# A conv, diffusion and group-norm kernel: a PSUM quarter emptied ahead of D, norm constants first, statistics over pairs, and a sum of diffusivities made by two DMAs

## What was changed

Five things. ScalarE's `sobel_square(1, 1, 0)` stands in front of `d_of(0)`. VectorE makes the batch-norm constants ahead of the first sums of x, and the load of `mats` goes from ScalarE's queue to SyncE's, behind x. A Newton step of the reciprocal square root takes three operations instead of four. For tile 1 the sum `coef[2] = coef[4] + coef[5]`, from which D and A0 are made, is no longer a VectorE operation: a plain DMA copies one part and a DMA that adds puts the other onto it. The second norm's statistics run over two images in one instruction (its two sets of results, of even and odd elements, belong to the two images), the aggregation goes, and the halves are combined by the small matmuls, which are now two for each sum.

```diff
--- before.py
+++ after.py
@@ -124,10 +124,10 @@
         rs_y = sb("rs_y", [128, NORMS])
         rs_t = sb("rs_t", [128, NORMS])
         wred = sb("wred", [128, 8])
-        stats = sb("stats", [128, BT, 2, 6])
-        mv = sb("mv", [128, TILES, BT, 2])
+        stats = sb("stats", [128, TILES, 2, BT, 3])
         minus1 = sb("minus1", [128, 1])
-        gn2 = sb("gn2", [128, TILES, 6, BT])
+        gn2 = sb("gn2", [128, TILES, 5, BT])
+        spreads = sb("spreads", [128, TILES, 2, BT])
         psum = ctx.enter_context(nc.psum_tensor("psum", [128, SLOTS, HALF], f32))
 
 
@@ -217,6 +217,7 @@
         outw_ready = sem("outw_ready")
         sobel_m_ready, dense_m_ready = sem("sobel_m_ready"), sem("dense_m_ready")
         u_ready, y_ready, sb_ready, d_ready = (sem(n) for n in ("u_ready", "y_ready", "sb_ready", "d_ready"))
+        row_part, column_part, sb_begun, sb_added = (sem(n) for n in ("row_part", "column_part", "sb_begun", "sb_added"))
         shifted_ready, a0_ready = sem("shifted_ready"), sem("a0_ready")
         source_ready, source_scaled = sem("source_ready"), sem("source_scaled")
         product, ring_free = sem("product"), sem("ring_free")
@@ -267,6 +268,7 @@
         def _(sp):
             for h in range(2):
                 sp.dma_start(half(x_in[0], h), x_nat[0][:, :, h * HALF:(h + 1) * HALF]).then_inc((x_loaded[0], x_loaded0b)[h], 16)
+            sp.dma_start(mats[:, :, :].rearrange("p m n -> p (m n)"), matrices).then_inc(mats_in, 16)
             for q in range(2):
                 sp.dma_start(taps_at[q][:, 0:4 * 6 * W], wide_taps[q]).then_inc(taps_in[q], 16)
             sp.dma_start(x_in[1], x_nat[1]).then_inc(x_loaded[1], 16)
@@ -279,6 +281,8 @@
             for i, col in enumerate(out_cols):
                 for k in range(2):
                     sp.dma_start(outp[64 * k:64 * k + 64, i:i + 1], col).then_inc(outp_in, 16)
+            sp.wait_ge(row_part, 2)
+            sp.dma_start(coef[:, 1, 2, :], coef[:, 1, 4, :]).then_inc(sb_begun, 16)
             for t in range(TILES):
 
                 if kept(STEPS - 1, t):
@@ -327,6 +331,9 @@
             pool.dma_start(e0[:, 0:N - C], minus_g[:, C:N], accum_op=ALU.add).then_inc(e_full, 16)
             pool.dma_start(e0[:, N - C:N], minus_g[:, 0:C], accum_op=ALU.add).then_inc(e_full, 16)
             other_channels(0)
+            pool.wait_ge(sb_begun, 16)
+            pool.wait_ge(column_part, 2)
+            pool.dma_start(coef[:, 1, 2, :], coef[:, 1, 5, :], accum_op=ALU.add).then_inc(sb_added, 16)
             first_source(0)
             other_rows(1)
             other_channels(1)
@@ -436,7 +443,10 @@
 
             def d_of(t):
 
-                act.wait_ge(sb_ready, t + 1)
+                if t:
+                    act.wait_ge(sb_added, 16)
+                else:
+                    act.wait_ge(sb_ready, 1)
                 copy(coef[:, t, 0, :], coef[:, t, 2, :], bias=1.0).then_inc(d_ready, 1)
 
             def a0_of(t):
@@ -454,7 +464,6 @@
 
 
             act.dma_start(bn[:, :, :].rearrange("p k n -> p (k n)"), norms).then_inc(bn_in, 16)
-            act.dma_start(mats[:, :, :].rearrange("p m n -> p (m n)"), matrices).then_inc(mats_in, 16)
             nc.scalar.preload_act_table_set("natural_log_exp_and_others")
             rsqrt_first(128, NORMS)
             act.wait_ge(ones_ready, 1)
@@ -494,8 +503,8 @@
             copy(minus_g, gN[0], scale=-1.0).then_inc(minus_ready, 1)
             sobel_square(1, 0, 0)
             sobel_square(1, 0, 1)
+            sobel_square(1, 1, 0)
             d_of(0)
-            sobel_square(1, 1, 0)
             sobel_square(1, 1, 1)
             wait_reader(act, "gx_1_0")
             wait_reader(act, "gx_1_1")
@@ -652,12 +661,11 @@
                 dve.wait_ge(rs_given, asked[0])
                 y, v, a = rs_y[0:p, 0:n], rs_in[0:p, 0:n], rs_t[0:p, 0:n]
                 then(V.tensor_tensor(a, y, y, ALU.mult))
-                then(V.tensor_tensor(a, a, v, ALU.mult))
-                then(V.tensor_scalar(a, a, -0.5, 1.5, ALU.mult, ALU.add))
+                then(stt(a, a, -0.5, v, ALU.mult, ALU.mult))
                 if wide:
                     y, a = (v.unsqueeze(2).broadcast_to([p, n, 2]) for v in (y, a))
                     dst = dst.rearrange("p (n e) -> p n e", e=2)
-                then(V.tensor_tensor(dst, y, a, ALU.mult))
+                then(stt(dst, a, 1.5, y, ALU.add, ALU.mult))
 
             def over_w(ap32):
 
@@ -725,14 +733,10 @@
             dve.wait_ge(bn_in, 16)
             gamma, beta, mean, var = (bn[:, i, :] for i in range(4))
             ask_rsqrt(V.tensor_scalar(rs_in[:, :], var, BN_EPS, None, ALU.add))
-            sum_x(0, 0)
-            sum_x(0, 1)
             rsqrt(128, NORMS, var)
             then(V.tensor_tensor(gamma, gamma, var, ALU.mult))
             V.tensor_scalar(scales[:, :, :].rearrange("p v g -> p (v g)"), gamma[:, 0:2 * CG], DT, None, ALU.mult)\
                 .then_inc(scales_ready, 1)
-            mean_of(0)
-            centre(0)
             then(V.tensor_tensor(mean, mean, gamma, ALU.mult))
             then(V.tensor_tensor(beta, beta, mean, ALU.subtract))
             then(V.tensor_scalar(shift[:, :], beta[:, 2 * CG:], DT, None, ALU.mult))
@@ -741,6 +745,10 @@
             signal(V.tensor_copy(shift_hi[32:33, :], shift[32:33, :]), shift_hi_ready, 1)
             V.tensor_tensor(shift_rows[32:33, :], shift[32:33, :], shift_hi[32:33, :].bitcast(f32), ALU.subtract)\
                 .then_inc(shift_ready, 1)
+            sum_x(0, 0)
+            sum_x(0, 1)
+            mean_of(0)
+            centre(0)
             sum_squares(0)
             sum_x(1, 0)
             ask_scale(0)
@@ -807,16 +815,19 @@
 
             def across_rows(t):
 
-                then(stt(coef[:, t, 4, :], coef[:, t, 1, :], S, coef[:, t, 3, :], ALU.add, ALU.mult))
+                dve.wait_ge(newton_ready, t + 1)
+                stt(coef[:, t, 4, :], coef[:, t, 1, :], S, coef[:, t, 3, :], ALU.add, ALU.mult).then_inc(row_part, 1)
 
             def across_columns(t):
 
                 if t:
                     wait_job(dve, "cv_1_3")
-                then(stt(coef[:, t, 5, :], coef[:, t, 0, :], S, coef[:, t, 3, :], ALU.add, ALU.mult))
+                stt(coef[:, t, 5, :], coef[:, t, 0, :], S, coef[:, t, 3, :], ALU.add, ALU.mult).then_inc(column_part, 1)
 
             def both_diffusivities(t):
 
+                dve.wait_ge(row_part, t + 1)
+                dve.wait_ge(column_part, t + 1)
                 signal(V.tensor_tensor(coef[:, t, 2, :], coef[:, t, 4, :], coef[:, t, 5, :], ALU.add), sb_ready, t + 1)
 
             def taken_out(t):
@@ -907,27 +920,27 @@
                                           half(coef[:, t, 0, :], h), ALU.add), f"tx_{t}_{h}")
                     wait_reader(dve, f"tx_{t}_{h}")
                     x1 = half(coef[:, t, 2, :], h).rearrange("p (j h b) -> p j h b", b=BT, h=H)
-                    for b in range(BT):
-                        ins = V.bn_stats(stats[:, b, h, :], x1[:, :, :, b])
-                then(ins)
-                for b in range(BT):
-                    ins = V.bn_aggr(mv[:, t, b, :], stats[:, b, :, :].rearrange("p a s -> p (a s)"))
-                signal(ins, mv_ready, t + 1)
+                    for b in range(0, BT, 2):
+                        V.bn_stats(stats[:, t, h, b:b + 2, :].rearrange("p b s -> p (b s)"), x1[:, :, :, b:b + 2])\
+                            .then_inc(mv_ready, 1)
 
             def spread(t):
 
-                wait_job(dve, f"mean2_{t}")
-                frees(V.tensor_copy(gn2[:, t, 0, :], slot_ap(f"mean2_{t}")[:, 0:BT]), f"mean2_{t}")
-                wait_reader(dve, f"mean2_{t}")
-                then(V.tensor_tensor(gn2[:, t, 1, :], mv[:, t, :, 0], gn2[:, t, 0, :], ALU.subtract))
-                then(V.tensor_tensor(gn2[:, t, 1, :], gn2[:, t, 1, :], gn2[:, t, 1, :], ALU.mult))
-                signal(V.tensor_tensor(gn2[:, t, 2, :], mv[:, t, :, 1], gn2[:, t, 1, :], ALU.add), q_ready, t + 1)
+                name = f"mean2_{t}"
+                wait_job(dve, name)
+                both = slot_ap(name)[:, 0:BT].unsqueeze(1).broadcast_to([128, 2, BT])
+                d = spreads[:, t, :, :]
+                then(stt(d, both, -0.5, stats[:, t, :, :, 1], ALU.mult, ALU.add))
+                then(V.tensor_tensor(d, d, d, ALU.mult))
+                signal(stt(d, stats[:, t, :, :, 2], 1.0 / (HALF // BT), d, ALU.mult, ALU.add), q_ready, t + 1)
+                frees(V.tensor_scalar(gn2[:, t, 0, :], slot_ap(name)[:, 0:BT], 0.5, None, ALU.mult), name)
 
             def second_norm(t):
 
                 wait_job(dve, f"var2_{t}")
                 rsqrt(128, BT, gn2[:, t, 3, :],
-                      V.tensor_scalar(rs_in[:, 0:BT], slot_ap(f"var2_{t}")[:, 0:BT], GN2_EPS, None, ALU.add))
+                      V.tensor_scalar(rs_in[:, 0:BT], slot_ap(f"var2_{t}")[:, 0:BT], 0.5, GN2_EPS, ALU.mult, ALU.add))
+                wait_reader(dve, f"mean2_{t}")
                 leave(f"var2_{t}")
```

(9 more changed lines are left out.)

## The computation

```python
x = x + _L0(_gn(x), ...)                    # group norm, then a diffusion block
x = x + relu(conv3x3(_gn(x), alpha * ternary(W)) + b)

# _L0, with s0 = _gn(x); K, DT, LAM2 = 5, 0.2, 4.0
g  = relu(bn(dwconv3x3(s0, wg)));  g1 = relu(bn(dwconv3x3(s0, wg1)))
gy, gx = sobel(s0)
Dx = 1 / (gy*gy/LAM2 + 1);  Dy = 1 / (gx*gx/LAM2 + 1)
ux = 0.5 * (roll(g, 1, axis=2) - roll(g, -1, axis=2))
vy = 0.5 * (roll(g1, 1, axis=3) - roll(g1, -1, axis=3))
Ax, Ay, Bx, By, E = g*DT, g1*DT, Dx*DT, Dy*DT, (ux + vy)*DT
D = 1 / (1 + 2*Bx + 2*By)
for _ in range(5):
    prev = h
    h = D*((1 - 2*Bx - 2*By)*h0 - 2*E*h + (2*Bx - Ax)*roll(h, 1, axis=2) + (2*Bx + Ax)*roll(h, -1, axis=2)
           + (2*By - Ay)*roll(h, 1, axis=3) + (2*By + Ay)*roll(h, -1, axis=3))
    h = h + D*2*DT*s0
    h0 = prev
return relu(bn(h))
```

## The kernel as it stood

| what | value |
| --- | --- |
| time, median of 3 (lowest to highest) | 296.47 us (295.97 to 297.54) |
| time of the profiled execution | 296.63 us |
| its span | 294.8 us |
| TensorE busy (matmuls) | 243.9 us (83%) |
| VectorE busy | 257.1 us (87%) |
| ScalarE busy | 130.0 us (44%) |
| mean granted clock of TensorE | 0.935 |
| chain that ended last: VectorE, TensorE | 60%, 25% of the span |

### Its profile

The page is one execution under the profiler, slowest core; times in us unless marked ns, Lnnn a source line. Parts: engine busy times, 40 slices in busy tenths (PEclk is TensorE's granted clock), DMA queues, the critical chain, the costliest instruction groups (busy, mean ns, idle before and its releaser), DMA issues.

```text
span 294.8 us, 5208 instructions
## 1 busy us (share of the span) xinstructions
PE 243.9 (83%) x2256; PEld 218.5 (74%) x2256; DVE 257.1 (87%) x221; ACT 130.0 (44%) x202; POOL 15.9 (5%) x35
## 2 busy tenths in 40 slices
PE   0127999979996999719999999999999967898793
PEld 0126799868894559709989999998989856866682
DVE  0899989999957968999999999999999998997820
ACT  2374677956915500650446232341611425235743
POOL 2000000003300100120100101010101000000000
PEclk9999999996555999987999999999999999899999
DMA  7910000008990240397330071548610030000123
GB/s 228 364 44 0 0 6 3 2 0 158 199 209 10 54 90 0 80 204 144 71 73 2 0 144 36 109 94 192 124 22 0 0 108 37 2 0 0 47 96 145
DMA packets 6758, 22.84 MB, mean 77 GB/s; under 512 B 2768, under 2 KB 3024, under 8 KB 4944
## 3 DMA queue, kind: packets, MB, share of 16 engines
q0 software_dynamic: 2160, 13.63, 23.2%
q1 hardware_dynamic: 4288, 8.16, 8.5%
q10 hardware_dynamic: 288, 0.72, 0.8%
HBM read 6.79 MB, written 2.10 MB: 30 GB/s over the span
## 4 chain that ended last, share of the span: by engine, by line
DVE 60%; PE 25%; issue 8%; DMA 2%; ACT 2%; SPq 0%; DVEq 0%; ACTq 0%
DVE ring L898 31%; PE psum L1115 7%; PE psum L1146 6%; DVE coef L637 5%; PE psum L1232 4%; DVE first_two L981 4%; PE psum L1156 3%; DVE stats L911 3%; DMA ring<-in_x 2%; DVE coef L941 2%; PE psum L1093 2%; PE psum L1063 2%; ACT coef L369 2%; DVE coef L906 2%; DVE lo_s L722 2%
## 5 line engine op out<-in xcount | busy, mean ns | idle before, releaser
L898 DVE TENSOR_TENSOR ring<-coef,state 128x2048 f32<-128x2048 f32 x51 | 113.5, 2288 | 5.0 <-PE psum L1156 4.7
L1156 PE MATMUL psum<-mats,ring 128*128 128x128 f32 x816 | 98.1, 280 | 13.3 <-DVE ring L898 13.2
L1156 PEld LDWEIGHTS psum<-mats,ring 128*128 128x128 f32 x816 | 92.9, 145 | 17.0 <-DVE ring L898 16.6
L369 ACT ACTIVATE state<-psum 128x1024 f32<-128x1024 f32 x36 | 35.1, 1028 | 87.0 <-PE psum L1156 72.7
L637 DVE SCALAR_TENSOR_TENSOR coef<-coef 128x2048 f32<-128x2048 f32 x16 | 36.6, 2290 | 6.4 <-PE psum L1115 5.5
L1115 PEld LDWEIGHTS psum<-coef,state 32*128 32x128 f32 x672 | 27.2, 253 | 1.6 <-issue 1.6
L1115 PE MATMUL psum<-coef,state 32*128 32x64 f32 x672 | 27.8, 340 | 0.0
L369 ACT ACTIVATE coef<-psum 128x512 f32<-128x512 f32 (+1 forms) x22 | 17.2, 789 | 13.1 <-PE psum L1115 9.2
L1232 PE MATMUL psum<-hi,dense_m 128*128 128x512 f32 x48 | 19.4, 404 | 0.5 <-DVE lo L947 0.5
L1232 PE MATMUL psum<-lo,dense_m 128*128 128x512 f32 x48 | 18.9, 393 | 0.0
L369 ACT ACTIVATE coef<-coef 128x2048 f32<-128x2048 f32 (+1 forms) x10 | 17.6, 1781 | 2.4 <-DVE coef L820 2.3
(11 more groups left out here) (130 smaller groups left out, 278.1 us busy)
## 6 DMA issues: line engine op xcount, KB each, us to landing
first_two<-coef POOLq DMA_DIRECT2D x7, 1024.0 KB, 7.3
coef<-coef POOLq DMA_DIRECT2D x4, 1024.0 KB, 9.0
coef<-in_x SPq DMA_DIRECT2D x2, 1024.0 KB, 5.9
coef<-in_wide_taps SPq DMA_DIRECT2D x3, 384.0 KB, 7.9
ring<-in_x SPq DMA_DIRECT2D x2, 512.0 KB, 6.7
ring<-in_x SPq DMA_DIRECT2D x1, 1024.0 KB, 10.2
out<-coef SPq DMA_DIRECT2D x2, 512.0 KB, 3.1
out<-coef SPq DMA_DIRECT2D x4, 256.0 KB, 2.9
```

The costliest lines, as they stand in the source:

```text
L369: return nc.scalar.activation(dst, src, func, **kw)
L898: V.tensor_tensor(wc(ring[:, slot, :]), wc(coef[:, t, a, :]), h_at(t, k, dw, dc), ALU.mult)\
L1156: ins = mm(slot_ap(name)[:, (j % 8) * 128:(j % 8) * 128 + 128], src[:, j * 128:j * 128 + 128], ident, is_transpose=True, start=first and j ...
```

## Measured

The kernel now needs 4.5% less time.

The kernel after the change took 284.35 us (median of four executions) beside 297.0 us of the kernel before: a ratio of 0.955, 95% interval 0.948 to 0.962. One of the four took 304.9 us at a mean granted clock of 0.83 and is left out of the ratio; the other three took 282.28 to 284.66 us, their median being 284.03 us. The profiled execution took 284.03 us, with a span of 282.2 us where it was 294.8 us; the mean granted clock rose from 0.935 to 0.966.

A forecast was written before the change was run, and what follows sets the result against it. VectorE is busy for most of the span, but TensorE decides in the middle. 296.5 - 8.7 (middle) - 2.0 (start) - 2.6 (end) = about 283 us; predicted 283.5 us, range 280 to 290.5.

The forecast's parts named there:

- The middle: Tile 1's convolution to VectorE's fourth product: divergence near 84 instead of 92.74 us, fourth product 8.5 to 9 us sooner.
- The chain: No pause before tile 1's convolution, full clock, convolution ending about 12 us earlier, then divergence and VectorE's fourth product moving earlier.
- The step that fell short: Tile 1's convolution: with the quarter emptied first, no pause and full clock; start 2.2 us, end about 12 us earlier.
- the term: The 8.7 us taken off for tile 1's convolution, the divergence and VectorE's fourth product.
- The sum by two DMAs: Tile 1's diffusivities: takes a pass of about 2.3 us off VectorE, but adds little as VectorE waits for TensorE there.
- The start: Constants fill VectorE's 3.06 us wait for x, squares' sum about 1.7 us sooner; shorter Newton steps bring this to 2 us.
- The end: Second norm: paired statistics save 2 us, no aggregation and shorter chains 1 us, less 0.4 for two more small matmuls.
- The step that missed: Second norm's statistics at the end: pairs should save 0.5 us a half, 2 us in all, counted in the time.

## Review

### Why the forecast of 283.5 us held, and which steps of it did not

**The main cause.** The kernel is faster above all because ScalarE empties one quarter of gx before it computes D of tile 0. That exchange by itself, in the kernel before, brought it from 296.82 to 288.43 us; taken back from the kernel after, it cost 6.3 us (290.69 us). With it TensorE no longer waits 2.24 us for that quarter, enters tile 1's depthwise convolution 2.3 us sooner and keeps a granted clock of 1.00 in it, where it had fallen to 0.50: the first 192 small matmuls take 5.59 us instead of 10.01 us. It also gets its next block of instructions before GpSimd's adding DMAs begin, and without that it would have stood still later, as shown below.

**The middle, forecast at 8.7 us, measured at about 8.6 us.** The chain was right: no pause, full clock, then a wait for ScalarE that takes part of the gain back (5.14 us instead of 2.35 us ahead of the divergence), and VectorE's fourth product moving with the divergence. In the trace of the kernel after, the work that decides when the divergence starts is no longer the convolution but VectorE's coefficients and then ScalarE, which itself waited 2.97 us for VectorE until 70.98 us. By that trace a still shorter convolution would bring nothing there.

**The step that fell short: that without the pause of 2.24 us nothing would take the clock.** A second pause can, and does when TensorE is not also early. When the first pause was filled with ten extra matmuls and nothing else was changed, the kernel took 296.22 us beside 296.82 us. The clock then stayed at 1.00 for the first 168 small matmuls, but after them TensorE stood for 2.51 us, and the clock fell after that. TensorE had come to the end of the instructions that it had, and their next block of 16 KB left the DMA queue only at 73.4 to 73.6 us, with GpSimd's adding DMAs running since about 68.5 us. With those DMAs held back as well, the block came at 69.2 to 69.4 us and the convolution ran through at full clock, from 67.0 to 80.2 us; the kernel took 297.01 us beside 297.41 us, as VectorE then waited for the sums that these DMAs make.

So starting 2.3 us sooner helped twice: there was no pause, and the block was loaded before the traffic began. In the kernel after it leaves in the stretch 65.0 to 65.2 us, and the adding DMAs move data from 65.2 us on. With the exchange alone in the kernel before, it leaves at 67.0 to 67.2 us, and the DMAs start after 68 us. With D put in front again in the kernel after, the convolution starts 1.8 us later, the DMAs start at 65.4 us, the block leaves only at 71.0 to 71.2 us, and TensorE stands for 2.68 us. So the term came out right by a margin of less than a microsecond in the kernel after, which the forecast had not seen: in that it was lucky. The same shortage seems to lie behind a stop of 0.50 us with the exchange alone: a further block left only at 74.0 to 74.2 us, and TensorE went on at 76.40 us. At half clock the shortage never showed: in the kernel before the block also leaves late, at 73.6 to 73.8 us, but TensorE works through its instructions about half as fast and has no stall.

On the pause itself the forecast was right as far as it went. In the microsecond from 69 us, with the adding DMAs running in both, the clock was 0.50 in the kernel before and 1.00 with the pause filled. With the DMAs held back and the pause kept, the profiled execution had a clock of 0.50 within 1.5 us of the convolution's start, at a DMA share of 0.00. One of its four executions, without a trace, took 296.73 us where the others took 308.74 us and more, so such a pause may not always take the clock. A pause of 1.46 us, with D put back in the kernel after, did not bring it down in the one execution that has a trace. The Trainium skill, "TensorE: Matmul & The Clock Gate" (Part 1), names a half and a full rate for the clock gate and says that it follows how busy TensorE has been; the windows here agree, with 0.50 and 1.00 and a value between them only where the clock changes.

For the stall, "Runtime: NRT & Kernel Launch" of the Trainium skill ("Instruction fetch mechanics") says that each engine's sequencer loads its instructions through a DMA queue of its own, in blocks of 16 KiB, and that this is mostly hidden. The size agrees with the packets here. It was not hidden here: TensorE stood for 2.51 us with the pause filled and 2.68 us with D put back, both beside adding DMAs, and not at all when these were held.

**The sum by two DMAs, forecast to add little.** Right: with tile 1's sum of diffusivities on VectorE again the kernel took 284.59 us beside 284.35 us. VectorE's wait for TensorE ahead of its fourth product shrank from 3.90 to 2.11 us; the fourth product began 0.96 us later in that trace, and TensorE's divergence, which ran that much slower, accounts for it. So the pass of 2.29 us fitted into the wait. D and A0 of tile 1 were done at 101.08 us, 4.4 us before VectorE used D at 105.51 us, so the DMAs were not late either.

**The start, forecast at 2.0 us, measured at 2.3 us.** The batch-norm constants ran in VectorE's wait for x, and the sums of squares began at 14.05 us instead of 16.00 us; at tile 1's grouped scaling VectorE was 2.3 us ahead (37.79 us instead of 40.08 us). This is read from the two traces alone, and the load of `mats` was not tried apart.

**The end, forecast at 2.6 us, measured at 1.7 us.** The step that missed is that what VectorE saves on the second norm's statistics would come off the time. The statistics got cheaper than forecast: for each tile they and the aggregation took 2.6 us instead of 4.8 us. But VectorE then waits for the first small matmul, 1.94 us in tile 0 and 1.82 us in tile 1, where it had waited not at all and 0.55 us. In tile 0 TensorE was still adding the source of the last step for tile 1, which hangs on ScalarE's copies of the state and not on the statistics; in tile 1 it was in the dense convolution that stands ahead of the small matmul in its list. The forecast took VectorE for the bottleneck there after it had become faster. This too is read from the traces; no run took the statistics alone.

### What to carry to other kernels

When an engine waits for a PSUM slot, look at what its reader does first; one instruction of 1.0 us moved ahead of one of 1.9 us was worth 8 us here, since TensorE also lost its clock after the pause. Before a stretch of many small matmuls is counted at full clock, ask whether its instructions arrive in time beside the DMA traffic. Filling a pause is not the same as starting sooner: the ten extra matmuls brought nothing like the 8 us. And once an operation is made shorter, look at which engine its next wait ends on: two of the five parts were absorbed there, wholly or in part.

### What the runs showed of the hardware that was not expected

- A load of instructions can wait behind adding DMAs: about four microseconds here (73.4 to 73.6 us with them, 69.2 to 69.4 us without), and TensorE stood for 2.5 us. It shows as idle time put down to issue, and as a packet of the instruction queue near it.
- Two kernels with much the same time can differ in this stretch: in its trace the kernel before lost its clock after the pause, the one with the pause filled after the stall, and they took 296.82 and 296.22 us.
- One instruction of statistics over 512 elements, in pairs that lie together, took 687 ns, one over 256 elements that lie four apart 608 ns: twice the elements for 79 ns more. Whether it is the number of instructions or the stride that costs was not separated.
